# Moving the heads' means and their sum from VectorE to GpSimd in a recommendation-attention kernel

## The chip, the cores and the metric

The kernel runs on all 8 NeuronCores of one Trainium2 chip. Each core takes an eighth of the batch; the cores exchange nothing. The metric is the device time of the slowest core, in microseconds (us), and the median of the runs is quoted. Engine names follow the profile: PE is TensorE, PEld its weight loads, DVE is VectorE, ACT is ScalarE, POOL is GpSimd, SP is SyncE.

## The reference

The batch has 2048 samples, and each has 39 features: 13 numbers, each multiplied by a learned vector and given a bias, and 26 categories, each looked up in a table of 1250 rows. Every feature becomes a vector of 64. Three attention layers with two heads of 32 follow, then one linear output and a sigmoid.

```python
x = jnp.concatenate([num_emb, cat_emb], axis=1)          # (b, 39, 64)
for l in range(3):
    Q, K, V = (x @ w.T).reshape(b, 39, 2, 32)            # for W_Q, W_K, W_V of the layer
    scores = jnp.einsum('bqhd,bkhd->bhqk', Q, K) / jnp.sqrt(32.)
    attn = jax.nn.softmax(scores, axis=-1)
    out = jnp.einsum('bhqk,bkhd->bqhd', attn, V).reshape(b, 39, 64)
    x = out @ W_O[l].T + x @ W_Res[l].T
logits = x.reshape(b, -1) @ W_final.T + b_final
return jax.nn.sigmoid(logits.squeeze(-1))
```

## The kernel before

**Tiling.** A core has 256 samples. A group is 6 samples (two halves of the 128 partitions by three), a chunk is two groups, and there are 22 chunks, the last one half full. All arithmetic is 32-bit. One chunk's scores of one layer are a tile of 103 partitions by 468 elements: two halves, two heads, three samples and 39 keys for every query row.

**Layers.** Products of weights are formed once ahead of the loop. In layers 0 and 1 the softmax is applied in full: maximum per row (line 746), subtraction (753), exponential on ScalarE (679), row sum (727), reciprocal (733), product (739). TensorE then turns the probabilities (425), ScalarE spreads them over the three samples (670), and TensorE mixes the values (456) on top of the residual product (447). ScalarE copies the sums out of PSUM as the next layer's tokens (`take_y`). The third layer doesn't need the whole result, only its product with the output weights. There `project_worth` (413) gives every key a worth, GpSimd multiplies the exponentials by it (`gain`, 307), VectorE sums the product over the keys (`head_logits`, 767), multiplies by the reciprocal of the row sums (`head_means`, 774) and adds the two heads (`add_heads`, 779) into `partial`. The residual's share goes another way: GpSimd multiplies the tokens by `skip_w` (297) and VectorE sums (`skip_logits`, 761). After the loop TensorE sums `partial` and `partial_skip`, and a short chain computes the sigmoid.

**Order of the work.** Every engine runs its own program in order and waits on semaphores. The order is written out by hand. Step i works at once on chunk i in layer 0 (`this`), chunk i-1 in layer 1 (`past1`), chunk i-2 into layer 2 (`past2`), chunk i-3 at the worth and the third exponentials (`past3`), chunk i-4 at the head sums (`past4`), and chunk i+1 (`ahead1`) has its tokens turned; chunks i+2 and i+3 have their numbers and table rows prepared. So the head sums first run in step 4, and `project_worth` in step 3.

**VectorE in a step:** `maxima` and `subtract` of layer 0, `head_logits`, row sums of layer 2, `head_means`, row sums, reciprocal and probabilities of layer 0, `maxima` and `subtract` of layer 1, `add_heads`, reciprocal of layer 2, `skip_logits`, `maxima` and `subtract` of layer 2, then row sums, reciprocal and probabilities of layer 1. The last of these releases `turn_probs(1, ...)` on TensorE in the next step.

**GpSimd in a step:** it waits for `val_done[0]` (TensorE's value product of layer 0), issues a first gather, computes the numbers' embedding in two instructions (278, 288), issues a second gather (247), then `multiply_skip` (297), `multiply_worth` (307), and a third gather. The gathers are indirect DMAs whose descriptors GpSimd writes; in the profile each is a busy span of GpSimd.

**ScalarE in the middle of a step:** exponentials of layer 0, `take_keys(1)`, `take_x(ahead1)` (the turned tokens of the next chunk), `take_y(1, past2)` (the second layer's sums, which the third layer reads), `take_values(0)`, `take_keys(2)`, then the spread of layer 0.

Small tiles such as `num_h`, `part_h` and `inv` have one buffer each, so a writer waits for the reader of the chunk before. The part of VectorE's loop around the change reads:

```python
if this is not None:
    maxima(0, this)
    subtract(0, this)
if past4 is not None:
    head_logits(past4)
if past3 is not None:
    sums(2, past3)
if past4 is not None:
    head_means(past4)
```

Of the kernel before, what the change touches and what calls it, by code (L numbers as in the profile page):

```python
# [64 lines left out]
def recsys_attention(nc, num, cat, tables, w_key, w_val, wres_t, w_fin, b_fin, out):  # L65
    with ExitStack() as ctx:
# [157 lines left out]
        with nc.Block() as block:  # L224
# [17 lines left out]
            def _(pool):  # L242
# [67 lines left out]


# [30 lines left out]
                for i in STEPS:  # L342
# [5 lines left out]
                    if ahead2:  # L348
                        multiply_numbers(ahead2)
                        add_bias(ahead2)  # L350
                    gather_next(i, 1)
                    if past2 is not None:
                        multiply_skip(past2)
# [275 lines left out]
            def _(act):  # L629
# [59 lines left out]
                for i in STEPS:  # L689
# [10 lines left out]
                    if past1 is not None:  # L700
                        take_keys(1, past1)
                    if ahead1:
                        take_x(ahead1)
                    if past2 is not None:
                        take_y(1, past2)
# [17 lines left out]
            def _(dve):  # L723
# [6 lines left out]
                def invert(n, c):  # L730
                    rows = rows_in(c)
                    dve.wait_ge(den_ready[n], c + 1)
                    nc.vector.reciprocal(inv[n][0:rows], den[n][0:rows]).then_inc(inv_ready[n], 1)  # L733
# [29 lines left out]
                def head_logits(c):  # L763

                    rows = rows_in(c)
                    dve.wait_ge(gain_ready, c + 1)
                    nc.vector.tensor_reduce(num_h[0:rows].rearrange("p t h j -> p (t h j)"),
                                            gain[0:rows].rearrange("p t h j k -> p (t h j) k"), AX, ALU.add).then_inc(num_done, 1)

                def head_means(c):  # L770
                    rows = rows_in(c)
                    dve.wait_ge(inv_ready[last_l], c + 1)
                    dve.wait_ge(num_done, c + 1)
                    nc.vector.tensor_tensor(part_h[0:rows], num_h[0:rows], inv[last_l][0:rows], ALU.mult).then_inc(part_done, 1)

                def add_heads(c):
                    rows = rows_in(c)
                    dve.wait_ge(part_done, c + 1)
                    nc.vector.tensor_tensor(partial[0:rows, :, c, :], part_h[0:rows, :, 0, :], part_h[0:rows, :, 1, :],  # L779
                                            ALU.add).then_inc(fin_done, 1)  # L780
# [54 lines left out]
                for i in STEPS:  # L835
                    ahead3, ahead2, ahead1, this, past1, past2, past3, past4 = chunks_at(i)
                    if this is not None:
                        maxima(0, this)
                        subtract(0, this)
                    if past4 is not None:  # L840
                        head_logits(past4)
                    if past3 is not None:
                        sums(2, past3)
                    if past4 is not None:
                        head_means(past4)
# [7 lines left out]
                    if past4 is not None:  # L853
                        add_heads(past4)
# [78 lines left out]
```

## Time and profile before

| what | us |
|---|---|
| median of 3 runs | 270.93 (269.55 to 272.57) |
| time of the profiled execution | 269.27 |
| its span, first to last instruction, slowest core (2) | 267.4 |
| spans of the eight cores | 261.4 to 267.4 |
| PE busy (5457 matmuls) | 231.8 (87% of the span) |
| DVE busy (432 instructions) | 210.8 (79%) |
| ACT busy (398) | 176.3 (66%) |
| POOL busy (166) | 134.9 (50%) |
| chain of work that ended last | PE 50%, DVE 37%, ACT 4%, issue 4% |

The profiled execution's time is 1.87 us more than its span; that rest lies around the first and last instruction. Busy shares are means over a start of about 20 us, a loop of about 220 us and an end of about 25 us. A row of the timeline gives the start and the duration in us, the engine, the line, the operation with the written and the read tiles, partitions by elements, and in brackets the idle time before it with the engine that ended it. The ends of matmuls are modelled by the profiler, so PE looks nearly full even where it waits.

### The profile page before, as it was taken

How to read it: one execution, taken by the hardware profiler on the slowest of the kernel's cores; microseconds unless marked ns; L12 is line 12 of the kernel's file. 1: busy time of each engine (PE TensorE's matmuls, PEld its weight loads, DVE VectorE, ACT ScalarE, POOL GpSimd, SP SyncE). 2: the span in 40 equal slices, each digit the busy share in tenths (PEclk: the TensorE clock that was granted, in tenths of full speed). 3: DMA queues.
4: the chain of work that ended last, by engine and by line, in shares of the span. 5: the costliest groups of instructions: out<-in, count | busy, mean ns of one | idle time of the engine just before them, and what ended most of it. 6: DMA issues, size and time to landing. Idle time of an engine off the chain costs nothing.

```text
span 267.4 us, 12443 instructions; the slowest of 8 cores (261.4 to 267.4 us)
## 1 busy us (share of the span) xinstructions
PE 231.8 (87%) x5457; PEld 182.4 (68%) x5457; DVE 210.8 (79%) x432; ACT 176.3 (66%) x398; POOL 134.9 (50%) x166
## 2 busy tenths in 40 slices
PE   5785879999999999999999999999999999877431
PEld 5653657787777777777777777778778678656321
DVE  3513456799999999999999999999999988893561
ACT  0024348878778778878868878877877877864320
POOL 4775416459448458458458457467467232022030
PEclk9999999999999999999999999999999999997655
DMA  3010000000000000000000000000000000000000
GB/s 73 16 22 12 4 12 13 13 13 10 10 13 10 10 10 13 12 12 13 10 10 13 10 10 14 10 10 15 11 10 13 6 2 5 2 2 2 0 5 0
DMA packets 3100, 3.06 MB, mean 11 GB/s; under 512 B 1918, under 2 KB 2060, under 8 KB 3046
## 3 DMA queue, kind: packets, MB, share of 16 engines
q0 software_dynamic: 2112, 1.77, 3.6%
q8 instruction: 44, 0.72, 1.2%
q1 hardware_dynamic: 686, 0.28, 0.7%
q10 hardware_dynamic: 248, 0.20, 0.3%
q14 instruction: 10, 0.08, 0.1%
HBM read 2.24 MB, written 0.00 MB: 8 GB/s over the span
## 4 chain that ended last, share of the span: by engine, by line
PE 50%; DVE 37%; ACT 4%; issue 4%; DMA 2%; POOL 0%; DVEq 0%; ACTq 0%
PE ps_ty L456 11%; PE ps_s L437 10%; PE ps_key L391 10%; DVE probs L753 8%; DVE partial L779 8%; DVE top L746 8%; PE ps_ty L425 7%; PE ps_val L402 5%; DVE probs L739 4%; DVE den L727 4%; ACT mix L670 3%; DVE inv L733 2%; PE ps_ty L447 2%; PE ps_x L378 2%; DVE partial_skip L761 1%
## 5 line engine op out<-in xcount | busy, mean ns | idle before, releaser
L670 ACT ACTIVATE mix<-ps_ty,same 117x312 f32<-117x312 f32 (+1 forms) x132 | 58.5, 516 | 26.8 <-PE ps_ty L425 26.8
L247 POOL DMA_INDIRECT tok_main<-in_tables,row_main x44 | 52.4, 1191 | 43.5 <-PE ps_val L402 33.8
L391 PE MATMUL ps_key<-x,key_w 64*64 64x234 f32 (+1 forms) x528 | 67.8, 368 | 0.9 <-ACT x L631 0.9
L746 DVE TENSOR_REDUCE top<-ps_s 103x12 f32<-103x468 f32 (+1 forms) x66 | 42.1, 638 | 20.9 <-PE ps_s L437 19.1
L631 ACT ACTIVATE keys<-ps_key 128x468 f32<-128x468 f32 (+1 forms) x66 | 37.4, 567 | 26.9 <-PE ps_key L391 26.9
L727 DVE TENSOR_REDUCE den<-probs 103x12 f32<-103x468 f32 (+1 forms) x66 | 41.8, 633 | 12.9 <-ACT probs L679 9.2
L456 PE MATMUL ps_ty<-mix,vals 117*64 117x117 f32 x688 | 45.8, 274 | 4.8 <-ACT mix L670 4.5
L425 PEld LDWEIGHTS ps_ty<-ident,probs 39*64 39x64 f32 (+1 forms) x1376 | 31.4, 132 | 23.0 <-issue 22.2
L391 PEld LDWEIGHTS ps_key<-x,key_w 64*64 64x64 f32 x528 | 42.6, 139 | 6.3 <-issue 1.4
L456 PEld LDWEIGHTS ps_ty<-mix,vals 117*64 117x64 f32 x688 | 36.1, 138 | 15.6 <-issue 14.5
L425 PE MATMUL ps_ty<-ident,probs 39*64 39x39 f32 (+1 forms) x1376 | 35.4, 224 | 12.8 <-DVE probs L739 10.8
L437 PE MATMUL ps_s<-keys,x 64*39 64x78 f32 x1548 | 43.0, 236 | 2.4 <-issue 2.3
L753 DVE TENSOR_TENSOR probs<-ps_s,top 103x468 f32<-103x468 f32 (+1 forms) x66 | 42.6, 645 | 2.3
L679 ACT ACTIVATE probs<-probs 103x468 f32<-103x468 f32 (+1 forms) x66 | 39.1, 593 | 5.4 <-DVE probs L753 5.3
L255 POOL DMA_INDIRECT tok_rest<-in_tables,row_rest x22 | 22.0, 998 | 37.4 <-PE ps_val L402 34.4
L437 PEld LDWEIGHTS ps_s<-keys,x 64*39 64x39 f32 x1548 | 32.0, 115 | 10.9 <-issue 8.1
L402 PE MATMUL ps_val<-val_w,x 64*53 64x128 f32 (+1 forms) x688 | 33.2, 284 | 0.3 <-issue 0.3
L297 POOL TENSOR_TENSOR skip<-x,skip_w 128x234 f32<-128x234 f32 (+1 forms) x22 | 14.6, 663 | 33.7 <-ACT x L631 33.2
L739 DVE TENSOR_TENSOR probs<-probs,inv 103x468 f32<-103x468 f32 (+1 forms) x44 | 28.4, 645 | 1.5
L307 POOL TENSOR_TENSOR gain<-probs,worth 103x468 f32<-103x468 f32 (+1 forms) x22 | 25.9, 1180 | 3.2 <-ACT probs L679 3.2
L447 PE MATMUL ps_ty<-x,res_w 64*64 64x234 f32 (+1 forms) x176 | 27.2, 367 | 0.0
L631 ACT ACTIVATE vals<-ps_val 117x512 f32<-117x512 f32 (+1 forms) x44 | 25.9, 588 | 0.0
(86 smaller groups left out, 233.7 us busy)
## 6 DMA issues: line engine op xcount, KB each, us to landing
tok_main<-in_tables,row_main POOLq DMA_INDIRECT x44
tok_rest<-in_tables,row_rest POOLq DMA_INDIRECT x22
key_in<-in_w_key ACTq DMA_DIRECT2D x1, 144.0 KB, 2.8
val_in<-in_w_val SPq DMA_DIRECT2D x1, 144.0 KB, 4.0
res_w<-in_wres_t SPq DMA_DIRECT2D x2, 32.0 KB
num_in<-in_num ACTq DMA_DIRECT2D x1, 52.4 KB
fin_in<-in_w_fin SPq DMA_DIRECT2D x1, 41.8 KB
cat_sb<-in_cat SPq DMA_DIRECT2D x1, 27.1 KB
```

The lines of the kernel that those rows point to most:

```text
L247: pool.indirect_dma_start(out=tok_main[:, c, t, :], out_offset=None, in_=tab_rows, in_offset=bass.IndirectOffsetOnAxis(ap=row_main[:, c, t ...
L391: last = nc.tensor.matmul(ps_key[half, h * G * TOK:h * G * TOK + groups_in(c) * TOK], key_w[half, n, h, :], tokens_of(n, c)[half], start=T ...
L402: last = nc.tensor.matmul(ps_val[first:end, t, g * H * E:(g + 1) * H * E], x[n][half, c % 2, g, first:end], val_w[half, n, :, :].rearrange ...
L425: last = nc.tensor.matmul(ps_ty[first:end, g, k:k + F], probs[n][0][rows, t, h, :, :].rearrange("p j k -> p (j k)")[:, first:end], ident[r ...
L437: last = nc.tensor.matmul(to[:, :, j, :], x[n][half, c % 2, g, j * F:(j + 1) * F], keys[n][half, g, j, :, :], start=True, stop=True, skip_ ...
L456: last = nc.tensor.matmul(ps_y[E * t:E * (t + 1), g * TOK:(g + 1) * TOK], vals[n][:, t, g, h, :], mix[n][:, t * H + h, :, g, :], start=Fal ...
L631: return nc.scalar.activation(to, of, ACT.Copy)
L670: last = nc.scalar.activation(mix[n][:, :, j, 0:groups_in(c), :].rearrange("p n g q -> p g n q"), ps_ty[0:TOK, 0:groups_in(c), TURNED:TURN ...
L679: nc.scalar.activation(probs_of(n, c)[0:rows], probs_of(n, c)[0:rows], ACT.Exp, scale=SCALE).then_inc(exp_ready[n], 1)
L727: nc.vector.tensor_reduce(den[n][0:rows].rearrange("p t h j -> p (t h j)"), probs_of(n, c)[0:rows].rearrange("p t h j k -> p (t h j) k"), ...
L746: nc.vector.tensor_reduce(top[n][0:rows].rearrange("p t h j -> p t (h j)"), ps_s[0:rows, :, 0:J * H * F].rearrange("p t (r k) -> p t r k", ...
L753: nc.vector.tensor_tensor(probs_of(n, c)[0:rows].rearrange("p t h j k -> p t (h j) k"), ps_s[0:rows, :, 0:J * H * F].rearrange("p t (r k) ...
```

## The change

GpSimd's program gets `head_means` and `add_heads`, with the waits that their inputs and single buffers need: `head_means` after the two instructions on the numbers and ahead of the second gather, `add_heads` behind that gather and ahead of `multiply_skip`. VectorE's program loses both; its `head_logits` goes from behind `subtract(0, ...)` to the head of the step; and `invert(2, ...)` and `head_logits` now wait for `part_done`, as `head_means` on the other engine reads what they overwrite. ScalarE's `take_y(1, past2)` goes ahead of `take_x(ahead1)`. Nothing changes for TensorE and SyncE.

```diff
--- before.py
+++ after.py
@@ -308,6 +308,20 @@
                                             probs_of(last_l, c)[0:rows].rearrange("p t h j k -> p (t h j k)"),
                                             worth[0:rows].rearrange("p t h j k -> p (t h j k)"), ALU.mult).then_inc(gain_ready, 1)
 
+                def head_means(c):
+                    rows = rows_in(c)
+                    pool.wait_ge(inv_ready[last_l], c + 1)
+                    pool.wait_ge(num_done, c + 1)
+                    if c:
+                        pool.wait_ge(fin_done, c)
+                    nc.gpsimd.tensor_tensor(part_h[0:rows], num_h[0:rows], inv[last_l][0:rows], ALU.mult).then_inc(part_done, 1)
+
+                def add_heads(c):
+                    rows = rows_in(c)
+                    pool.wait_ge(part_done, c + 1)
+                    nc.gpsimd.tensor_tensor(partial[0:rows, :, c, :], part_h[0:rows, :, 0, :], part_h[0:rows, :, 1, :],
+                                            ALU.add).then_inc(fin_done, 1)
+
 
                 nc.gpsimd.memset(slide[:], 0.0).then_inc(slides_made, 1)
                 pool.wait_ge(slides_made, 1)
@@ -348,7 +362,11 @@
                     if ahead2:
                         multiply_numbers(ahead2)
                         add_bias(ahead2)
+                    if past4 is not None:
+                        head_means(past4)
                     gather_next(i, 1)
+                    if past4 is not None:
+                        add_heads(past4)
                     if past2 is not None:
                         multiply_skip(past2)
                     if past3 is not None:
@@ -699,10 +717,10 @@
                         exponentials(0, this)
                     if past1 is not None:
                         take_keys(1, past1)
+                    if past2 is not None:
+                        take_y(1, past2)
                     if ahead1:
                         take_x(ahead1)
-                    if past2 is not None:
-                        take_y(1, past2)
                     if this is not None:
                         take_values(0, this)
                     if past2 is not None:
@@ -730,6 +748,8 @@
                 def invert(n, c):
                     rows = rows_in(c)
                     dve.wait_ge(den_ready[n], c + 1)
+                    if n == last_l and c:
+                        dve.wait_ge(part_done, c)
                     nc.vector.reciprocal(inv[n][0:rows], den[n][0:rows]).then_inc(inv_ready[n], 1)
 
                 def probabilities(n, c):
@@ -764,20 +784,10 @@
 
                     rows = rows_in(c)
                     dve.wait_ge(gain_ready, c + 1)
+                    if c:
+                        dve.wait_ge(part_done, c)
                     nc.vector.tensor_reduce(num_h[0:rows].rearrange("p t h j -> p (t h j)"),
                                             gain[0:rows].rearrange("p t h j k -> p (t h j) k"), AX, ALU.add).then_inc(num_done, 1)
-
-                def head_means(c):
-                    rows = rows_in(c)
-                    dve.wait_ge(inv_ready[last_l], c + 1)
-                    dve.wait_ge(num_done, c + 1)
-                    nc.vector.tensor_tensor(part_h[0:rows], num_h[0:rows], inv[last_l][0:rows], ALU.mult).then_inc(part_done, 1)
-
-                def add_heads(c):
-                    rows = rows_in(c)
-                    dve.wait_ge(part_done, c + 1)
-                    nc.vector.tensor_tensor(partial[0:rows, :, c, :], part_h[0:rows, :, 0, :], part_h[0:rows, :, 1, :],
-                                            ALU.add).then_inc(fin_done, 1)
 
 
                 dve.wait_ge(cat_loaded, 16)
@@ -834,15 +844,13 @@
 
                 for i in STEPS:
                     ahead3, ahead2, ahead1, this, past1, past2, past3, past4 = chunks_at(i)
+                    if past4 is not None:
+                        head_logits(past4)
                     if this is not None:
                         maxima(0, this)
                         subtract(0, this)
-                    if past4 is not None:
-                        head_logits(past4)
                     if past3 is not None:
                         sums(2, past3)
-                    if past4 is not None:
-                        head_means(past4)
                     if this is not None:
                         sums(0, this)
                         invert(0, this)
@@ -850,8 +858,6 @@
                     if past1 is not None:
                         maxima(1, past1)
                         subtract(1, past1)
-                    if past4 is not None:
-                        add_heads(past4)
                     if past3 is not None:
                         invert(2, past3)
                     if past2 is not None:
```

## Rows read from the trace of the kernel before

**Rows 1.** A stretch, core 2: us, busy us (instructions): PE, PEld, DVE, ACT, POOL; clock, DMA.

```profile
149.61:159.71 10.10, 9.72 (x251) 7.69 (x251) 9.48 (x19) 8.02 (x18) 6.12 (x7) 1.00 0.06 11
```

**Rows 2.** Timeline of one later step: start us, us, engine, line, operation, tiles.

```profile
151.24 0.99 POOL L247 DMA_INDIRECT tok_main<-in_tables,row_main  x1 [3.48 <-PE ps_val L402]
...
151.93 0.16 DVE L774 TENSOR_TENSOR part_h<-num_h,inv 103x12 f32<-103x12 f32 x1
...
154.87 0.65 POOL L297 TENSOR_TENSOR skip<-x,skip_w 128x234 f32<-128x234 f32 x1
...
155.30 1.39 DVE L779 TENSOR_TENSOR partial<-part_h 103x6 f32<-103x6 f32 x1
...
155.47 1.18 POOL L307 TENSOR_TENSOR gain<-probs,worth 103x468 f32<-103x468 f32 x1
...
159.15 0.65 DVE L739 TENSOR_TENSOR probs<-probs,inv 103x468 f32<-103x468 f32 x1
...
159.90 0.62 PE L425 MATMUL ps_ty<-ident,probs 39*64 39x39 f32 x31 [0.38 <-DVE probs L739]
```

**Rows 3.** The same timeline on core 7, the sum of the heads.

```profile
141.60 1.58 DVE L779 TENSOR_TENSOR partial<-part_h 103x6 f32<-103x6 f32 x1
...
141.96 1.18 POOL L307 TENSOR_TENSOR gain<-probs,worth 103x468 f32<-103x468 f32 x1
```

**Rows 4.** Line 779 in all: duration ns min/median/max, first and last start.

```profile
L779 DVE TENSOR_TENSOR partial<-part_h x22: 147/1398/1432, 64.3 to 260.6; 103x6 f32<-103x6 f32 x21, 39x6 f32<-39x6 f32 x1
```

**Rows 5.** Timeline of one early step on core 2, before line 779 first runs.

```profile
49.13 0.62 PE L425 MATMUL ps_ty<-ident,probs 39*64 39x39 f32 x31
...
49.37 0.65 DVE L753 TENSOR_TENSOR probs<-ps_s,top 103x468 f32<-103x468 f32 x1
...
51.09 0.60 ACT L679 ACTIVATE probs<-probs 103x468 f32<-103x468 f32 x1
...
51.80 0.58 PE L456 MATMUL ps_ty<-mix,vals 117*64 117x117 f32 x8
...
52.09 0.45 POOL L288 TENSOR_TENSOR tok_num<-tok_mul,num_in 78x128 f32<-78x128 f32 x1
...
52.42 0.37 ACT L631 ACTIVATE x<-ps_ty 128x234 f32<-128x234 f32 x1
...
52.65 0.65 DVE L739 TENSOR_TENSOR probs<-probs,inv 103x468 f32<-103x468 f32 x1
...
52.72 1.47 POOL L247 DMA_INDIRECT tok_main<-in_tables,row_main  x1 [0.18 <-issue]
...
53.70 0.25 PE L425 MATMUL ps_ty<-ident,probs 39*53 39x39 f32 x2
...
54.22 0.66 POOL L297 TENSOR_TENSOR skip<-x,skip_w 128x234 f32<-128x234 f32 x1
...
54.91 0.40 DVE L761 TENSOR_REDUCE partial_skip<-skip 128x6 f32<-128x234 f32 x1
...
54.99 0.61 PE L437 MATMUL ps_s<-keys,x 64*39 64x78 f32 x24
...
55.66 0.65 DVE L746 TENSOR_REDUCE top<-ps_s 103x12 f32<-103x468 f32 x1 [0.35 <-PE ps_s L437]
...
57.83 0.65 DVE L739 TENSOR_TENSOR probs<-probs,inv 103x468 f32<-103x468 f32 x1
...
58.84 0.28 PE L425 MATMUL ps_ty<-ident,probs 39*64 39x39 f32 x5
```

**Rows 6.** Timeline, two marks of TensorE late in the loop.

```profile
213.63 1.03 PE L437 MATMUL ps_s<-keys,x 64*39 64x78 f32 x24
...
220.47 0.63 PE L425 MATMUL ps_ty<-ident,probs 39*64 39x39 f32 x31
```

**Rows 7.** GpSimd's instructions grouped by line and shape: count, busy us, mean ns, idle.

```profile
L278 POOL TENSOR_TENSOR tok_mul<-num_in 78x128 f32<-78x128 f32 x22 | 9.1, 414 | 3.8 <-PE ps_val L402 3.3
...
L324 POOL TENSOR_SCALAR_AFFINE_SELECT same<-same 128x3 f32<-128x3 f32 x1 | 0.2, 189 | 0.0
```


## The prediction

> **What bounds the kernel now.** I read a stretch of one later step first: of its 10.10 us VectorE is busy 9.48 and TensorE 9.72, with the clock fully granted [rows 1]; busy shares don't say which of the two waits for the other. So I asked the timeline of this step and of an early one, before any head sum runs, which wait ends last. In the later step the turning of layer 1's probabilities at 159.90 stands behind an idle time of 0.38 that VectorE's line 739 ends [rows 2]; in the early one the same instruction at 49.13 and at 58.84 waits for nothing, and line 739 had ended at 57.83 + 0.65 = 58.48 [rows 5]. VectorE is the bound in the later steps, TensorE with its links to ScalarE in the early one, and that second bound lies at 58.84 - 49.13 = 9.71 us a step, 0.39 less than 10.10.
>
> What fills VectorE is one line. The sum of the heads works on 6 elements a row and takes 1.39 us: it starts at 155.30, inside GpSimd's `skip` (154.87 to 155.52), and ends at 156.69, with the end of `gain` (155.47 + 1.18 = 156.65) [rows 2]. Over all 22 chunks its shortest is 0.147, its median 1.398 [rows 4]. On core 7 it starts before `gain` does and still ends with it, at 143.18 against 143.14 [rows 3]. It reads two tiles in SBUF while GpSimd reads SBUF, and it is kept out until GpSimd pauses. So some 1.25 of each 1.39 is a wait, not work.
>
> **The change, part by part.** I measure within the early step, as it has everything but the head sums.
>
> VectorE loses line 779 (1.39) and line 774 (0.16) [rows 2], 1.55 a step. From 9.48 [rows 1] that leaves some 7.9 in a step, well under 9.71. So VectorE stops being the bound, and the gain is 10.10 - 9.71, not 1.55.
>
> GpSimd gets two instructions of 12 and 6 elements. No such product is in the trace; the nearest rows are 0.19 for a mask of 3 elements and 0.41 for a product of 128 [rows 7]. On the line between them 12 elements cost 0.19 + 9/125 x 0.22 = 0.21; I take 0.20 for each and keep 0.41 as the upper end. What waits behind them is the second gather and `skip`, then VectorE's `skip_logits`, then `maxima(2)`. `skip_logits` ends at 54.91 + 0.40 = 55.31, `maxima(2)` starts at 55.66 once the scores are there (54.99 + 0.61 = 55.60; idle 0.35), and at the end of the step VectorE has 58.84 - 58.48 - 0.09 = 0.27 to spare [rows 5] (0.09 is the handover, rounded down: where TensorE waits, line 739 ends at 159.15 + 0.65 = 159.80 and TensorE starts at 159.90 [rows 2]). So `skip` may come 0.35 + 0.27 = 0.62 later for nothing, and 0.39 later still before the step is as long as now: it is slower than before only above 1.01.
>
> How much later it comes depends on who is first at 52.6. The numbers end at 52.09 + 0.45 = 52.54, VectorE's probabilities of layer 0 (line 739, two SBUF tiles) start at 52.65, and the gather, beside them, takes 1.47 instead of the 0.99 that one takes alone [rows 2, 5]: it ends 0.89 after line 739 does, so part of what the means cost is already paid.
> - GpSimd first: means 52.59 to 52.79, line 739 then 52.81 to 53.46, gather to 54.35, sum of heads to 54.58, `skip` from 54.60, 0.38 later than 54.22. Below 0.62: free. Line 739 ends 0.16 later; TensorE turns its result at 53.70, 0.40 after its present end of 53.30 [rows 5], so that is covered too.
> - VectorE first: the means end at 53.50, gather 53.68 to 54.67, sum of heads to 54.90, `skip` from 54.92, 0.70 later: 0.08 over the cover.
> - At 0.41 each: 0.78 in the first order (0.16 over), 1.12 in the second (0.50 over, slower than now).
> Starts 0.05 apart in the numbers' end and the means' start favour the first order, and 0.20 is the nearer price: I take no cost. The gather does not keep VectorE out: line 774 took 0.16 inside one (151.93, gather 151.24 to 152.23) [rows 2].
>
> The Trainium skill, in "GPSIMD Engine Reference", section "Engine selection", speaks against the move: elementwise work belongs on VectorE, and GpSimd is about twice as slow with two inputs. With line 774's 0.16 doubled to 0.32, my estimate by that page is `skip` 0.62 later in the first order and 0.94 in the second, which is a gain ahead of the last terms of 6.2 or of 1.1 where my rows give 6.3 or 5.0. No row shows GpSimd at this size.
>
> `head_logits` at the step's head puts 0.55 to 0.63 ahead of `maxima(0)`. `subtract(0)` ends at 49.37 + 0.65 = 50.02, and the exponentials it feeds start at 51.09, behind ScalarE's spread [rows 5]. Cover 1.07, used 0.6. If VectorE also came 0.27 later, it would still do; with more the exponentials would be late next. The product it sums ended in the step before, so it waits for nothing.
>
> ScalarE's swap: `take_y` starts at 52.42, 0.04 after the last mixing matmul (51.80 + 0.58 = 52.38) [rows 5]. `take_x` ahead of it only fills that wait, so it comes no earlier; `take_x` and `take_values` come up to 0.4 later, and TensorE wants the first only at the end of the step. Nil; bounds +-0.04 a step.
>
> The new waits on `part_done`: `invert(2)` at the earliest 54.64 or so, right behind `subtract(1)`, finds the means done at 52.8 to 53.7. Nil. No DMA is added; the second gather moves by 0.2 to 0.4 for a chunk whose tokens are read steps later.
>
> **The sum.** The head sums run in the steps from 58.84 to 220.47, 16 steps in 161.63 us [rows 5, 6]. At 9.71 they take 155.4: 6.3 saved. Off comes one long score product of TensorE (1.03 at 213.63, against 0.61 at 54.99) [rows 5, 6], which now hides in its wait for VectorE and then wouldn't: 0.4. After the last chunk two instructions of 0.20 on GpSimd with a handover from VectorE take the place of two of about 0.16: 0.1 more. Sum 5.8. Against the profiled execution that is 269.27 - 5.8 = 263.5; that execution lies 1.66 under the median of 270.93, so against the median I say 265.1.
>
> **Rivals.**
> 1. *GpSimd's queue takes a part back.* `skip` comes 0.78 to 0.94 later and `maxima(2)` with it. At 0.78 the step is 9.87, the saving 16 x 0.23 = 3.7, less 0.1: 267.3. In its worst form (1.12 later) steps are 10.21, 16 x 0.11 = 1.8 slower: 272.8. For it: two handovers on GpSimd and a price never seen. Against: the mask at 0.19 [rows 7]. Chance 0.12, and 0.04 for the worst form.
> 2. *The wait is not removed but handed on.* If line 779's 1.39 had another cause, or another line of VectorE now stands beside `gain` as long, steps stay at 10.10: 271. For it: `gain` still runs there. Against: line 761, which reads one SBUF tile, took only 0.40 at 54.91 while GpSimd went on, and `maxima` reads PSUM [rows 5]. Chance 0.06.
> 3. *Slower: GpSimd keeps the probabilities of layer 0 out.* On core 7 a VectorE instruction that was waiting was passed over by GpSimd's next one [rows 3]. If line 739, arriving at 52.65 during the means, is passed over by the gather too (52.97 to 53.96), it ends at 54.6 and TensorE turns its result at 54.7 instead of 53.70: 1.0 a step on TensorE's own path, steps of 10.7, 16 x 0.6 = 9.6 slower, 280. It decides once line 739 is 0.3 late and loses to the kernel before at 0.7. Against: line 774 inside a gather, and the pause of some 0.18 ahead of each gather. Chance 0.03.
> Something else, such as a lower granted clock: 0.02.
>
> **How the numbers follow.** My forecast, steps of 9.7 to 9.8, has 0.73. The median moved between 269.55 and 272.57 over three runs, so even this case reaches from 262.8 to 266.8. The range goes on to rival 1's 267.3 with the same spread, to 268.8; the worst form and rivals 2 and 3 (0.15 together) stay out. About 1% (2.7 us) is what a measurement of this kernel can tell from no change: faster by more takes the forecast and three quarters of rival 1's first form, 0.82; within 1% the rest of it, rival 2 and the worst form, 0.14; slower 0.04.
>
> **What would show it.** Right: steps of 9.7 between marks of line 425; no idle time there ended by VectorE's line 739; `part_h` and `partial` on GpSimd at about 0.2 each; VectorE busy near 8 a step; `skip` 0.4 later against its step, with `maxima(2)` waiting for the scores and not for line 761. Wrong: `skip_logits` waiting for `skip` and `maxima(2)` right behind it (rival 1); line 739 of layer 0 longer than 0.65 by more than 0.3 (rival 3); exponentials of layer 0 waiting for line 753 (the head's edge); or steps of 9.7 with the time given back in the last 40 us.

## The result, and the profile after

Side by side in the same session, the changed kernel took a median of 275.87 us (four runs, 275.15 to 277.85) and the kernel before 270.24 (four runs, 268.32 to 272.57). The ratio is 1.0244, with a 95% interval of 1.0154 to 1.0334: about 2.4% slower. (Ratios leave out single executions in which the cores of one die ran at a lower clock; the ranges beside medians hold them.) The prediction was 265.1, in a range of 262.8 to 268.8, with a chance of 0.04 for slower. The profiled execution took 275.77.

The page of the changed kernel, of its slowest core (7): span, busy times, the chain of work that ended last, and one group of instructions (busy us, mean ns of one | idle time ahead of them and what ended it).

```profile
span 272.8 us, 12487 instructions; the slowest of 8 cores (256.7 to 272.8 us)
...
PE 237.5 (87%) x5457; PEld 181.9 (67%) x5457; DVE 188.5 (69%) x388; ACT 178.1 (65%) x398; POOL 139.5 (51%) x210
...
PE 76%; DVE 11%; issue 4%; ACT 4%; DMA 2%; POOL 1%; POOLq 0%; DVEq 0%; ACTq 0%
...
L766 DVE TENSOR_REDUCE top<-ps_s 103x12 f32<-103x468 f32 (+1 forms) x66 | 42.3, 642 | 43.4 <-PE ps_s L455 41.5
```

The change does to the engines what it says: VectorE is busy 188.5 us instead of 210.8 and has left the chain (11% instead of 37%), and GpSimd has 44 instructions more. Yet VectorE's `maxima` (now L766) have waited 41.5 us for scores. The spans of the cores say where to look.

```profile
core 2: 258.2 us, clock 0.959
...
core 7: 272.8 us, clock 0.959
die 0 (median of its cores): 258.4 us, clock 0.958
die 1 (median of its cores): 270.5 us, clock 0.962
```

Four cores finish in 256.7 to 258.8, less than any core of the kernel before (261.4 to 267.4). The four of the other die take 267.4 to 272.8, at the same granted clock. The metric is the slowest core. So the result is two results, and I took one step on either die. T below is the start of `turn_probs(1, ...)` in a step. Core 2, T = 142.83: first the stretch of the whole step (us, busy times of PE, PEld, DVE, ACT, POOL), then its timeline.

```profile
142.83:152.53 9.70, 9.70 (x251) 7.71 (x251) 8.25 (x17) 7.92 (x19) 6.24 (x9) 1.00 0.06 12
```

```profile
146.00 0.62 PE L455 MATMUL ps_s<-keys,x 64*39 64x78 f32 x24
146.19 0.21 POOL L317 TENSOR_TENSOR part_h<-num_h,inv 103x12 f32<-103x12 f32 x1
146.34 0.65 DVE L759 TENSOR_TENSOR probs<-probs,inv 103x468 f32<-103x468 f32 x1
...
146.61 1.27 POOL L247 DMA_INDIRECT tok_main<-in_tables,row_main  x1 [0.21 <-issue]
146.91 0.64 DVE L766 TENSOR_REDUCE top<-ps_s 103x12 f32<-103x468 f32 x1
147.39 0.25 PE L443 MATMUL ps_ty<-ident,probs 39*53 39x39 f32 x2
147.91 0.21 POOL L322 TENSOR_TENSOR partial<-part_h 103x6 f32<-103x6 f32 x1
148.07 0.64 POOL L297 TENSOR_TENSOR skip<-x,skip_w 128x234 f32<-128x234 f32 x1
```

Core 7, T = 144.05, in the same two views.

```profile
144.05:154.53 10.48, 9.97 (x254) 7.53 (x255) 8.23 (x17) 8.18 (x19) 6.22 (x9) 1.00 0.06 12
```

```profile
147.22 0.62 PE L455 MATMUL ps_s<-keys,x 64*39 64x78 f32 x24
147.42 0.21 POOL L317 TENSOR_TENSOR part_h<-num_h,inv 103x12 f32<-103x12 f32 x1
147.57 0.65 DVE L759 TENSOR_TENSOR probs<-probs,inv 103x468 f32<-103x468 f32 x1
147.79 0.61 PE L465 MATMUL ps_ty<-x,res_w 64*64 64x234 f32 x4
147.84 0.61 ACT L649 ACTIVATE vals<-ps_val 117x512 f32<-117x512 f32 x1
147.84 1.26 POOL L247 DMA_INDIRECT tok_main<-in_tables,row_main  x1 [0.22 <-issue]
149.17 0.65 DVE L766 TENSOR_REDUCE top<-ps_s 103x12 f32<-103x468 f32 x1 [0.96 <-PE ps_s L455]
149.34 0.62 PE L443 MATMUL ps_ty<-ident,probs 39*64 39x39 f32 x31
```

Up to the gather the steps agree within 0.02 us: scores of layer 1 at T + 3.17, `part_h` at T + 3.36, the probabilities at T + 3.52, the second gather at T + 3.79. Then they part. On core 2 `maxima(1)` follows at T + 4.08. On core 7 it starts at T + 5.12, although the scores end at 147.84 and VectorE is free from 148.22; and `turn_probs(0)`, which needs the probabilities (done at 148.22) and TensorE's own residual product L465 (done at 148.40), starts at 149.34 = T + 5.29 instead of T + 4.56. Both come just behind the gather's end at 149.10. These two, which wait for TensorE, come late; ScalarE's `take_values` at 147.84 is on time, as on core 2.

It isn't the reader that is slow. The trace also records when a semaphore is raised. On core 7 the signal of layer 1's scores is raised at 149.15, 1.54 after the start of their last matmul, and VectorE starts 0.02 behind the signal. Where no gather is near (experiment 6) the signal comes 0.27 after that start, on either die. On core 2 it comes 0.41 after it: late by 0.14, which costs nothing, as VectorE is busy with the probabilities until about then.

Nor is it the moving of the rows. From the gather's start to `maxima(1)`'s the DMA engines of core 7 are idle (the last two figures are their busy share and GB/s); the rows are moved only after that:

```profile
147.84:149.17 1.33, 1.33 (x13) 0.82 (x12) 0.37 (x1) 0.60 (x2) 1.30 (x2) 1.00 0.00 0
...
149.55:150.55 1.00, 0.92 (x48) 0.68 (x40) 0.97 (x3) 0.83 (x3) 1.00 (x2) 1.00 0.20 43
```

The two steps shown are not special. Of the 60 steps from 4 to 18 on cores 4 to 7, 37 have `maxima(1)` about 1.0 late and 23 about 0.3 late (T + 4.36 to 4.44); on cores 0 to 3 it is at T + 4.08 or 4.09 in all 60.

The marks of `project_worth` show what that sums to, over 16 steps with head sums (steps 4 to 19; all but the last issue gathers). The first two rows are core 2, the next two core 7.

```profile
53.95 0.61 PE L431 MATMUL ps_val<-x,out_w 64*39 64x117 f32 x16
...
209.69 0.68 PE L431 MATMUL ps_val<-x,out_w 64*39 64x117 f32 x16
```

```profile
59.21 0.61 PE L431 MATMUL ps_val<-x,out_w 64*39 64x117 f32 x16
...
224.63 0.68 PE L431 MATMUL ps_val<-x,out_w 64*39 64x117 f32 x16
```

Core 2 takes 155.74 us, core 7 takes 165.42 (cores 4 to 7: 162.1 to 165.9). The same marks of the kernel before are 161.57 apart on its core 2 and 161.22 on its core 7. The loop gained 5.5 on one die and lost 3.9 on the other. A third figure is older than the change. Of each core, line 431 (413 before) with its first and last start, here core 7 after:

```profile
L431 PE MATMUL ps_val<-x,out_w x344: 258/260/398, 49.5 to 261.6; 64*39 64x117 f32 x172
```

It is 49.5 on core 7 and 47.4 to 47.6 on cores 4 to 6, but 44.3 on core 2. Before the change it was 47.6 on core 2 and 44.2 on core 7; there cores 0 to 3 were the late die. So in these profiles one die enters the loop 3 to 5 us late in both kernels. Which die it is changed from one session to another, and was the same for all kernels of a session; the three sessions of experiments ran on three different chips. I call it the late die; its clock is not lower.

The late die was already marked in the kernel before, in every step. Its core 2, then of the late die (T = 149.79), and its core 7, of the other (T = 146.38):

```profile
154.05 0.65 DVE L746 TENSOR_REDUCE top<-ps_s 103x12 f32<-103x468 f32 x1
```

```profile
150.46 0.64 DVE L746 TENSOR_REDUCE top<-ps_s 103x12 f32<-103x468 f32 x1
```

`maxima(1)` starts at T + 4.26 there and at T + 4.08 here, with the second gather at T + 3.59 and 3.58. The large delay also occurs without any head product: in step 2 of the changed kernel on core 7 (T = 40.63) the gather starts at T + 3.58 and `maxima(1)` at T + 5.11. On the late die's other cores it is at T + 4.25 to 4.35 in that step.

```profile
44.21 1.48 POOL L247 DMA_INDIRECT tok_main<-in_tables,row_main  x1 [0.18 <-issue]
...
45.74 0.65 DVE L766 TENSOR_REDUCE top<-ps_s 103x12 f32<-103x468 f32 x1 [0.95 <-PE ps_s L455]
```

### The profile page after: what moved, and what is told of

Its sections match the earlier page's. It is cut to its first block, busy times and chain, and to the rows that moved or that the text cites. A ratio compares the mean times of both kernels' runs of the same rounds, so it can differ in the third digit from the quotient of the medians.

```text
span 272.8 us, 12487 instructions; the slowest of 8 cores (256.7 to 272.8 us)
## 1 busy us (share of the span) xinstructions
PE 237.5 (87%) x5457; PEld 181.9 (67%) x5457; DVE 188.5 (69%) x388; ACT 178.1 (65%) x398; POOL 139.5 (51%) x210
## 4 chain that ended last, share of the span: by engine, by line
PE 76%; DVE 11%; issue 4%; ACT 4%; DMA 2%; POOL 1%; POOLq 0%; DVEq 0%; ACTq 0%
PE ps_s L455 19%; PE ps_ty L474 16%; PE ps_key L409 15%; PE ps_ty L443 7%; PE ps_ty L465 6%; PE ps_val L420 5%; DVE top L766 4%; PE ps_val L431 4%; DVE probs L773 4%; ACT mix L688 2%; PE ps_x L396 2%; DMA tok_rest<-in_tables,row_rest 1%; DVE probs L759 1%; DMA cat_sb<-in_cat 1%; DVE den L745 1%
## 5 line engine op out<-in xcount | busy, mean ns | idle before, releaser
L247 POOL DMA_INDIRECT tok_main<-in_tables,row_main x44 | 49.4, 1122 | 45.9 <-PE ps_val L420 32.9
L766 DVE TENSOR_REDUCE top<-ps_s 103x12 f32<-103x468 f32 (+1 forms) x66 | 42.3, 642 | 43.4 <-PE ps_s L455 41.5
L409 PE MATMUL ps_key<-x,key_w 64*64 64x234 f32 (+1 forms) x528 | 68.8, 371 | 0.9 <-ACT x L649 0.9
L474 PE MATMUL ps_ty<-mix,vals 117*64 117x117 f32 x688 | 46.7, 278 | 4.3 <-ACT mix L688 4.0
L409 PEld LDWEIGHTS ps_key<-x,key_w 64*64 64x64 f32 x528 | 43.2, 141 | 6.4 <-issue 1.4
L474 PEld LDWEIGHTS ps_ty<-mix,vals 117*64 117x64 f32 x688 | 37.0, 141 | 15.4 <-issue 14.4
L455 PE MATMUL ps_s<-keys,x 64*39 64x78 f32 x1548 | 42.3, 235 | 3.9 <-DVE probs L773 2.1
L443 PEld LDWEIGHTS ps_ty<-ident,probs 39*64 39x64 f32 (+1 forms) x1376 | 27.0, 131 | 27.1 <-issue 26.9
L443 PE MATMUL ps_ty<-ident,probs 39*64 39x39 f32 (+1 forms) x1376 | 31.0, 224 | 11.5 <-DVE probs L759 4.9
L420 PE MATMUL ps_val<-val_w,x 64*53 64x128 f32 (+1 forms) x688 | 32.2, 285 | 0.0
L465 PE MATMUL ps_ty<-x,res_w 64*64 64x234 f32 (+1 forms) x176 | 27.2, 368 | 0.0
L649 ACT ACTIVATE x<-ps_ty 128x234 f32<-128x234 f32 (+1 forms) x44 | 16.0, 364 | 13.8 <-PE ps_ty L474 13.7
```

Source lines behind the costliest of these rows:

```text
L247: pool.indirect_dma_start(out=tok_main[:, c, t, :], out_offset=None, in_=tab_rows, in_offset=bass.IndirectOffsetOnAxis(ap=row_main[:, c, t ...
L409: last = nc.tensor.matmul(ps_key[half, h * G * TOK:h * G * TOK + groups_in(c) * TOK], key_w[half, n, h, :], tokens_of(n, c)[half], start=T ...
L420: last = nc.tensor.matmul(ps_val[first:end, t, g * H * E:(g + 1) * H * E], x[n][half, c % 2, g, first:end], val_w[half, n, :, :].rearrange ...
L443: last = nc.tensor.matmul(ps_ty[first:end, g, k:k + F], probs[n][0][rows, t, h, :, :].rearrange("p j k -> p (j k)")[:, first:end], ident[r ...
L455: last = nc.tensor.matmul(to[:, :, j, :], x[n][half, c % 2, g, j * F:(j + 1) * F], keys[n][half, g, j, :, :], start=True, stop=True, skip_ ...
L465: last = nc.tensor.matmul(ps_y[half, 0:groups_in(c) * TOK], res_w[half, n, :], tokens_of(n, c)[half], start=True, stop=False, skip_group_c ...
```

## The experiments

The theories on record name what could hold TensorE's results back on one die. Spans are of the profiled execution. Where the intervals decide, the ratio is to the kernel before in the same session (270.04, 270.15 and 270.13 us in the three).

**1. ScalarE's order as before, in the changed kernel.**

```diff
-                    if past2 is not None:
-                        take_y(1, past2)
                     if ahead1:
                         take_x(ahead1)
+                    if past2 is not None:
+                        take_y(1, past2)
```

> The changed kernel with ScalarE's order as before (take_x ahead of take_y); the move to GpSimd and head_logits at the step's head stay. In the changed kernel cores 0 to 3 take 9.70 us a step (spans 257 to 259) and cores 4 to 7 take 10.0 to 10.5 (267 to 273), where top(1) on VectorE starts 5.1 us into the step (counted from the turning of layer 1's probabilities) instead of 4.1 and the turning of layer 0's at 5.3 instead of 4.6. Theory S (ScalarE's order causes this stall, as a step of core 7 shows it already before the first head mean runs): all cores at 9.7 a step, spans 256 to 260, time 260 to 262. Theory G (GpSimd's two instructions ahead of and behind the gather cause it): cores 4 to 7 stay slow, time 274 to 277.

Measured: 274.76 us, ratio 1.0182 (1.0080 to 1.0284), spans 266.9 to 271.4 on the late die and 256.3 to 258.1 on the other. The delay stays: the swap is not its cause.

**2. The swap alone, in the kernel before.** The reverse of that diff, on the kernel before.

> The kernel before with nothing changed but ScalarE's order (take_y ahead of take_x). Theory S: some cores get the stall, with line 779's wait on top; their steps are 10.4 or longer and the time is 274 or more. Theory G: as the kernel before, 270, steps of 10.1 on all cores.

Measured: 269.87, ratio 0.9992 (0.9948 to 1.0036). The swap is worth nothing, as forecast.

**3. `take_x` behind `take_values`, in the changed kernel.**

```diff
-                    if ahead1:
-                        take_x(ahead1)
                     if this is not None:
                         take_values(0, this)
+                    if ahead1:
+                        take_x(ahead1)
```

> The changed kernel with ScalarE's take_x behind take_values(0) too, so that it ends some 0.6 us later than in the changed kernel. Theory S1 (it is the moment at which take_x runs or ends, 3.5 to 3.9 us into the step, next to the end of TensorE's scores of layer 1): the stall goes or changes, 260 to 264. Theory S2 (it is take_y waiting idle for TensorE at the head of this row of copies): the stall stays, cores 4 to 7 at 267 or more, 274 to 277. Theory G: 274 to 277 too.

Measured: 276.06 and 280.75 in two executions, spans 266.3 to 272.8 and 255.9 to 256.8. The delay stays in this order of ScalarE too.

**4. The second gather behind `multiply_skip`.**

```diff
-                    gather_next(i, 1)
                     if past4 is not None:
                         add_heads(past4)
                     if past2 is not None:
                         multiply_skip(past2)
+                    gather_next(i, 1)
```

> The changed kernel with GpSimd's second gather issued behind multiply_skip instead of between the two head instructions. In the changed kernel the stall ends at 5.1 us into the step, just behind the end of this gather at 5.05. If the gather's descriptor writing is what holds the others up, the stall leaves this place: top(1) back at 4.1 on all cores, 260 to 264, unless it comes back beside the gather's new place. If the gather has no part in it, cores 4 to 7 stay at 10.0 to 10.5 a step, 274 to 277.

Measured: 277.57 and 281.01 in two executions, spans 272.1 to 275.6 and 257.2 to 258.1. Timeline of core 1, late die, T = 145.08:

```profile
149.16 0.64 DVE L766 TENSOR_REDUCE top<-ps_s 103x12 f32<-103x468 f32 x1
...
150.04 0.55 PE L443 MATMUL ps_ty<-ident,probs 39*64 39x39 f32 x26
150.08 1.02 POOL L247 DMA_INDIRECT tok_main<-in_tables,row_main  x1 [0.18 <-issue]
...
151.56 1.35 ACT L688 ACTIVATE mix<-ps_ty,same 117x312 f32<-117x312 f32 x3 [0.72 <-PE ps_ty L443]
```

`maxima(1)` is back at T + 4.08, on time. The gather, now at T + 5.00, holds back the next result instead: ScalarE's spread waits 0.72 for probabilities that were turned by about 150.6, and starts at T + 6.48; on core 6, of the other die, it starts at T + 5.73. The delay goes with the gather.

**5. Both head operations behind the second gather.**

```diff
-                    if past4 is not None:
-                        head_means(past4)
                     gather_next(i, 1)
                     if past4 is not None:
+                        head_means(past4)
                         add_heads(past4)
```

> The changed kernel with both head instructions on GpSimd issued behind the second gather instead of around it, so that this gather starts as in the kernel before, 3.6 us into the step, 0.07 behind the start of VectorE's probabilities of layer 0. Theory D (what counts is where the second gather runs against the other engines' work: 0.2 us later than before it delays the releases of TensorE on four of the cores): this gather stands where it stood, so the steps are 9.70 on all cores, spans 256 to 261, time 260 to 263. Theory H (GpSimd's two small products themselves cause it, wherever they are): four cores stay at 10.0 to 10.5, time 274 or more.

Measured: **264.58** (263.95 to 265.58), ratio 0.9798 (0.9735 to 0.9862): faster than either kernel. Core 6, late die, T = 147.42:

```profile
151.01 1.47 POOL L247 DMA_INDIRECT tok_main<-in_tables,row_main  x1 [0.18 <-issue]
151.65 0.64 DVE L765 TENSOR_REDUCE top<-ps_s 103x12 f32<-103x468 f32 x1
151.98 0.25 PE L442 MATMUL ps_ty<-ident,probs 39*53 39x39 f32 x2
...
152.50 0.22 POOL L317 TENSOR_TENSOR part_h<-num_h,inv 103x12 f32<-103x12 f32 x1
```

The gather is back at T + 3.59, where the kernel before has it. `maxima(1)` is 0.15 late (T + 4.23), as in the kernel before on its late die, and `turn_probs(0)` is on time (T + 4.56). Most steps are 9.70 to 9.77 on every core. Spans are 257.6 to 258.4 on one die and 261.0 to 261.7 on the other, which still enters the loop late (first line 430 at 48.6 on core 6, 44.1 on core 1). Theory D had left that out, so its 260 to 263 was too low.

**6. No second gather at all.** The indirect DMA of `gather_next(i, 1)` is left out, its tile is cleared once at the start, and the waits count one DMA less; those tokens are then zero.

> The changed kernel with the second gather of each step left out (one of the two halves of a chunk's table rows stays zero, so part of the computation is on other data; the tile is cleared once at the start). Theory D: without a gather there no core stalls, steps 9.70 on all cores, time 256 to 262. Theory H: four cores at 10.0 to 10.5, 272 or more.

Measured: 262.07 (261.83 to 262.31), ratio 0.9703 (0.9630 to 0.9775), spans 257.7 to 259.7 over all eight cores. The delay in the loop is gone, and so is most of the late entry (first line 430 at 45.1 to 46.1 on cores 4 to 7, 44.7 to 45.0 on the others). Both head products are still on GpSimd, the first at T + 3.36 as in the changed kernel, so they are not the cause.

**7. The gather later in the kernel before, and nothing else of the change.** A product of 12 elements on spare tiles stands ahead of it.

```diff
+                    if past4 is not None:
+                        pool.wait_ge(spare_done, past4 + 1)
+                        nc.gpsimd.tensor_tensor(spare_out[:], spare_in[:], spare_in[:],
+                                                ALU.mult).then_inc(spare_done, 1)
                     gather_next(i, 1)
```

> The kernel before with one product of 12 elements on spare tiles put on GpSimd ahead of the second gather from step 4 on, as head_means stands there in the changed kernel; VectorE keeps both head instructions. Theory D: the gather starts 3.8 instead of 3.6 us into the step and four cores get the stall on top of VectorE's wait: steps of 10.4 to 11 there, time 276 or more. Theory H2 (it takes VectorE's relief, steps of 9.7, for the stall to come): as the kernel before, 270.

Measured: 273.15 (272.24 to 274.06), ratio 1.0113 (1.0025 to 1.0200), spans 265.8 to 270.4 and 262.0 to 262.9. Core 5, late die, T = 152.35:

```profile
155.52 0.62 PE L443 MATMUL ps_s<-keys,x 64*39 64x78 f32 x24
155.71 0.20 POOL L356 TENSOR_TENSOR spare_out<-spare_in 103x12 f32<-103x12 f32 x1
...
156.10 1.30 POOL L249 DMA_INDIRECT tok_main<-in_tables,row_main  x1 [0.18 <-issue]
...
157.44 0.65 DVE L752 TENSOR_REDUCE top<-ps_s 103x12 f32<-103x468 f32 x1 [0.93 <-PE ps_s L443]
```

With a start of T + 3.75 instead of 3.59 the large delay comes often (`maxima(1)` about 1.0 late in 28 of 60 steps of the late die, and in none of 68 steps of the late die in the profile of the kernel before), with the heads still on VectorE. A part of it is hidden, as VectorE's 10.10 us set the step: the 16 steps take 161.6 to 166.3 on the late die, against 161.2 to 161.6 before. So the direction of theory D came and its size, 276 or more, did not.

**8. The second gather right behind the first.** Both head operations follow the numbers.

```diff
                     gather_next(i, 0)
+                    gather_next(i, 1)
...
                     if past4 is not None:
                         head_means(past4)
-                    gather_next(i, 1)
-                    if past4 is not None:
                         add_heads(past4)
```

> The changed kernel with the second gather right behind the first, ahead of the numbers' embedding, and both head instructions behind the embedding. The second gather then runs from 2.4 to 3.5 us into the step, where TensorE releases little. Theory D: no stall from it at 3.8 to 5.1; but the embedding's products now meet VectorE's probabilities of layer 0 at 3.5 and keep them out, up to 0.9, so the steps may be 10 to 10.5 on all eight cores alike. Theory H: the four slow cores as in the changed kernel and the others at 9.70.

Measured: 280.97 (280.90 to 281.04), ratio 1.0402 (1.0326 to 1.0479), spans 274.0 to 278.9 and 256.8 to 258.2. Core 6, late die, T = 155.92:

```profile
158.13 1.02 PE L473 MATMUL ps_ty<-mix,vals 117*64 117x117 f32 x16
...
158.66 0.98 POOL L247 DMA_INDIRECT tok_main<-in_tables,row_main  x1 [0.30 <-issue]
...
160.20 0.36 ACT L648 ACTIVATE x<-ps_ty 128x234 f32<-128x234 f32 x1 [1.28 <-PE ps_ty L473]
```

The mixing ends at 159.15, inside the gather's 158.66 to 159.64, and `take_y` starts 1.05 behind it; on time it starts 0.04 behind it [rows 5]. Everything after that is 1.0 late, and steps are 10.7. On the other die they are 9.70 with the same order, and the mildly longer `multiply_numbers` (0.67 to 0.70) costs nothing there. The expectation missed twice: this place is not free of results of TensorE, and no delay is common to all eight cores.

**9. The move alone.** As 5, with ScalarE's order and the place of `head_logits` as in the kernel before.

> The kernel before with the two head instructions moved to GpSimd and nothing else: both stand behind the second gather, head_logits stays behind subtract(0), and ScalarE's order is the old one. The version with all three edits and the heads behind the gather took 264.6. If the two other edits are worth nothing, as the prediction had it and as ScalarE's order alone measured (ratio 0.999), this is 263.5 to 266 too; if head_logits at the step's head has a share, it differs by more than 1.5.

Measured: 266.64 (264.11 to 271.99), ratio 0.9852 (0.9791 to 0.9914). It carries most or all of the gain. It is 2.1 above experiment 5, more than the 1.5 set beforehand, but the two ran in different sessions and their ratios' intervals overlap, so whether `head_logits` at the head adds anything can't be told.

**10. No first gather.** The first gather of a step is left out (its tiles are cleared at the start, those tokens are zero), and a spare product of 390 elements takes about its time.

```diff
-                    gather_next(i, 0)
+                        pool.wait_ge(spare_done, this + 1)
+                        nc.gpsimd.tensor_tensor(spare_out[:], spare_in[:], spare_in[:],
+                                                ALU.mult).then_inc(spare_done, 1)
```

> The changed kernel with the first gather of each step left out and a product of 390 elements on spare tiles, about 1.0 us, in its place, so that the second gather stays at 3.8 us into the step (part of the table rows stay zero, so part of the computation is on other data; the tiles are cleared once at the start). The first gather's rows land 3.4 to 3.9 us into the step, just where the second gather starts and TensorE's release of the scores of layer 1 is due at 3.83. Theory L (it takes the landing of one gather and the issue of the next together): no stall, steps 9.70 on all cores, 257 to 263. Theory I (the issue of the second gather alone holds the releases back): four cores at 10.0 to 10.5, 272 or more.

Measured: 272.65 (272.62 to 272.68), ratio 1.0106 (1.0073 to 1.0140), spans 269.5 to 270.8 and 259.1 to 261.1. Core 1, late die, T = 154.73:

```profile
157.91 0.62 PE L459 MATMUL ps_s<-keys,x 64*39 64x78 f32 x24
...
158.07 1.02 POOL L249 DMA_INDIRECT tok_main<-in_tables,row_main  x1 [0.21 <-issue]
...
159.55 0.65 DVE L770 TENSOR_REDUCE top<-ps_s 103x12 f32<-103x468 f32 x1 [0.65 <-PE ps_s L459]
```

The product took 0.83, so the gather came at T + 3.34 and not at 3.8. The delay is there: `maxima(1)` at T + 4.82, steps of 10.15. It needs no first gather still landing; the second gather is enough. The earlier start also tells that "not later than the kernel before" is not the condition for no delay. The times differ for another reason as well: the late die enters the loop at 49.6 to 51.8 here.

**11. Both head operations ahead of the second gather.**

```diff
                     if past4 is not None:
                         head_means(past4)
-                    gather_next(i, 1)
-                    if past4 is not None:
                         add_heads(past4)
+                    gather_next(i, 1)
```

> The changed kernel with both head instructions ahead of the second gather. The sum of the heads then meets VectorE's probabilities of layer 0 and is kept out until 4.2 us, so the gather starts at about 4.4 and ends at 5.4. Theory D (the gather holds back what TensorE releases while it runs, on four of the cores): the release of the scores of layer 1 at 3.83 is on time (top(1) at 4.1), those due at 4.37 (residual), 5.16 (keys of layer 2) and 5.62 are late, some to 6; steps 9.9 to 10.8 there, time 266 to 280. A time of 265 with all cores at 9.70 would say that only the release at 3.83 can be hit.

Measured: 269.77 (267.48 to 270.60, eight runs), ratio 0.9989 (0.9948 to 1.0030), spans 263.4 to 267.0 and 255.7 to 260.3. Core 1, late die, T = 149.34:

```profile
152.99 0.57 POOL L322 TENSOR_TENSOR partial<-part_h 103x6 f32<-103x6 f32 x1
...
153.75 1.02 POOL L247 DMA_INDIRECT tok_main<-in_tables,row_main  x1 [0.19 <-issue]
...
155.33 1.35 ACT L687 ACTIVATE mix<-ps_ty,same 117x312 f32<-117x312 f32 x3 [0.23 <-PE ps_ty L442]
```

`add_heads` takes 0.57, kept out by VectorE's L758 until 153.51. The gather comes at T + 4.41; `maxima(1)` is on time, the spread starts at T + 5.99 instead of 5.66, and steps are about 10.03. Same time as the kernel before: a gain on one die, a smaller delay on the other.

**Together.** The second gather's start against the late result, on the late die:

| kernel | second gather | late result: waiter starts, on time | step |
|---|---|---|---|
| 8 | T + 2.74 to 3.72 | `take_y` 4.28, 3.28 | 10.7 |
| 10 | T + 3.34 to 4.36 | `maxima(1)` 4.82, 4.08 | 10.15 |
| 5 | T + 3.59 to 5.06 | `maxima(1)` 4.23, 4.08 | 9.7 |
| changed | T + 3.79 to 5.05 | `maxima(1)` 5.12, 4.08 | 10.5 |
| 11 | T + 4.41 to 5.43 | spread 5.99, 5.66 | 10.0 |
| 4 | T + 5.00 to 6.02 | spread 6.48, 5.73 | 10.5 |
| 6 | none | none | 9.7 |

Shown: on the four cores of one die, a gather issued by GpSimd can hold back results of TensorE, to between 1.3 and 1.6 us after the gather's start in five of these six placements; which result is hit goes with where the gather stands; and taking the gather away takes the delay away. It is the signal that comes late, and it comes before that gather's rows are moved. The step pays where a late result is one that the next engine is ready for.

Open: why one die so much more than the other. Why some results inside a gather are on time: in experiment 11 `take_keys(2)`, which waits for TensorE, starts at T + 5.19 on either die, inside the gather of 4.41 to 5.43, and the first gather of every step (T + 1.45) delays nothing that shows. Why the delay is mostly 0.15 at T + 3.59, where line 759, started at T + 3.52, stands beside the gather from its start, why it is 1.0 in one step with the same start, and why at T + 3.78 it is now 0.3 and now 1.0. And whether the last matmuls end late with their signal or only the signal is late, as ends of matmuls are modelled. No placement in the last 1.5 us of a step was tried.

## Why the prediction was wrong, step by step

**VectorE's bound and what lies behind it: right, on the die that is not late.** The step fell from 10.10 to 9.70, and 16 steps took 155.74, where the prediction's 155.4 and 0.4 make 155.8. VectorE is busy 8.25 in a step ("near 8"), and `turn_probs(1)` no longer waits for it.

**The price on GpSimd: right; what it moves: less than forecast.** `part_h` and `partial` take 0.21 each, for 0.20; the doubled price of 0.32 did not come. The means start at T + 3.36 and line 759 at T + 3.52 as before, so the race at 52.6 did not take place and line 759 is not 0.16 later. `skip` starts at T + 5.24, where the early step of before has 54.22 - 49.13 = 5.09 [rows 5]: 0.15 later, not 0.38, because the gather, 0.20 later, stood only 1.27 instead of 1.47 and ended at the same time. That is inside the cover of 0.62.

**The swap of ScalarE: right** (experiment 2, nothing). `head_logits` at the head cost nothing that shows in the steps of 9.70; what it does alone was not isolated.

**The step that failed is the second gather.** The prediction said "No DMA is added; the second gather moves by 0.2 to 0.4 for a chunk whose tokens are read steps later", and costed it at nothing. It asked when the gather's data are wanted, not what its issue does to others while it runs. On the late die that shift of 0.20 costs up to 0.8 a step: 165.42 against 155.74 over the 16 steps, 9.7 us, which is more than the 5.5 gained. Experiment 7 shows the delay without the move, and 5 takes it back by exchanging the gather with the means: 264.58, 0.5 under the 265.1 that was forecast. So the sum held for a kernel in which the gather stays in its place.

The lower end of the range, 262.8, does not follow from the spread that the prediction names (265.1 less 1.4 is 263.7); it had no part in the miss.

**What a second core would have shown.** All terms were read on core 2, which was of the late die, and one row on core 7. Core 2's `maxima(1)` at T + 4.26 against core 7's at T + 4.08, beside the second gather, was there to be seen, but only by comparison. The spans of before, 265.1 to 267.4 on one die against 261.4 to 265.5 on the other, at about equal clocks, already said that one die does something that the other does not. The entries into the loop, 47.6 against 44.2, said the same, and experiment 6 puts most of that on gathers too. None of these was explained before the gather was moved.

**The rivals.** Rival 1 (GpSimd's queue) did not decide: `skip_logits` does wait 0.38 for `skip`, but `maxima(2)` still waits for its scores. Rival 2 fell: no line took over the wait of 779. Rival 3 had the sign and, with steps of 10.7 and 280, nearly the size, but the wrong place: line 759 took its 0.65 on both dies and was not passed over. A slower case with a mechanism of its own was worth more than 0.04, because a transfer's issue was moved on every step and its effect on other engines had no row.

VectorE and GpSimd do hold each other up in the rows: a gather that starts during line 759 takes 1.26 to 1.48. It takes 0.98 to 1.02 where it stands alone, and 1.02 too in experiment 10, where it starts 0.18 before that product. The Trainium skill, "SBUF — State Buffer", section "SBUF: two separate sides", says that GpSimd can't write descriptors while VectorE runs an operation in its two-port mode. Line 759 is a product of two tiles in SBUF, and no run here shows its mode. The same section says of the engines' ports to SBUF that "PE, ACT, and DVE's dedicated pair never wait on anyone". For ScalarE the trace agrees (`take_values` on time at 147.84). TensorE's late signals don't decide it, as no run shows that a port is behind them.

## What to carry to other kernels

A gather issued by GpSimd can be an event for other engines, so a change that shifts one by 0.2 us can shift a cost: list which hand-overs fall into its time, on the slowest cores as well as on a good one. When spans differ by die at equal clock, take one step on either die, line by line, ahead of any sum. And try an operation that is moved to GpSimd behind a gather before in front of it: here the same move made the kernel 2.4% slower in one place and 2.0% faster one instruction later.

## What the runs showed of the hardware that was not expected

On one die of the chip, results of TensorE reached waiting engines up to 1.1 us late while or shortly after GpSimd issued an indirect DMA of 0.98 to 1.48 us, before its data moved. On core 7 the signal of layer 1's scores was raised 1.54 us after the start of their last matmul, where 0.27 is usual. On the other die the same order cost nothing (`maxima(1)` at T + 4.08 on core 2, T + 5.12 on core 7), although the signal was 0.14 late there too. ScalarE's copy of the values beside it was on time. Which die it is differed between sessions, and so between chips. In the kernel before that die is some 3 us late ahead of the loop already, most of which went with the second gathers, and a later version would begin there: 264.58 has 261.7 on its slowest core and 257.6 on its fastest.
